# A new hand-written order on three engines for the last third of a fused decoder layer

## The chip, the cores and the metric

The kernel runs as one program on the 8 cores of one Trainium2 chip. Each core works alone on two of the 16 sequences; nothing is exchanged. The metric is device time in microseconds (us) of the slowest core. Four cores share a die: cores 0 to 3 and cores 4 to 7.

Engine names as in the profile: PE is TensorE's matmul, PEld its weight load, DVE is VectorE, ACT is ScalarE, POOL is GpSimd, SP issues the transfers.

## What is computed

One decoder layer on 16 sequences of 128 tokens of width 256, all in float32. Three residual blocks follow one another, each behind a layer norm:

```
x = x + attn(layernorm(x))       # 32 query heads, 8 key/value heads of 64, mask, a sink logit per head
x = x + xattn(layernorm(x), ctx) # 16 heads against a 64-wide latent context
x = x + ffn(layernorm(x))        # 8 experts of width 128, the top 2 of a router, silu(g) * u
```

The last block needs, per token, the router's logits, a rank of the eight experts, the weights of the best two, and for every expert `gate`, `up` and `down` products:

```
logits = router_in @ router_w.T;  probs = softmax(logits);  topw, topi = top_k(probs, 2)
a = silu(flat @ gate_w) * (flat @ up_w)
y = sum over experts of cw[e] * (a[e] @ down_w[e]) * 4
```

## The kernel before

Each core holds two sequences (`NB` = 2), 0 and 1. The heads are worked through in twelve units: units 0 to 7 are self-attention (four per sequence, eight heads each), units 8 to 11 cross-attention (8 and 9 of sequence 0, 10 and 11 of sequence 1). The cross-attention weights are folded ahead into `fold_a` (queries straight to latent queries) and `fold_n` (latents straight to the output). Then come the experts, as four pieces (sequence b, half h) of four experts each, written (0,0), (0,1), (1,0), (1,1); i = 2b + h.

A cross unit n goes through these steps, one engine each:

- PE `latent_queries` (L633), ACT copies them to SBUF (L1249);
- PE `scores` into the two `score_ps` banks (L500), DVE `peaks` takes the masked row minimum of the negated scores (L961), eight heads, and ACT `exponentials` follows (L1260), eight heads;
- DVE `inverse_sums` (L977), POOL normalises (L1453). For units 10 and 11 both work by halves of four heads, and two heads of the last half of unit 11 are normalised by DVE (`normalise_last`, L984);
- PE `turn_weights` transposes the probabilities, four at a time, into the two `turn_ps` banks (L425); ACT or DVE copies them out (L1272, L1274, L994);
- PE `weigh_values` into `pv_ps` (L538); ACT takes the high half (`take_heads`, L1280) and DVE the low half (L907);
- PE `project_out` adds into `y_ps` (L432, L434, L442).

Products with big weights are made of three: high by high, high by low, low by high. `accumulate` issues first all that needs the left operand's high half only (L432, L434), then a callback `between()`, then, behind a wait, what needs its low half (L442). With `between` another product is put inside an open accumulation.

When a sequence's cross-attention is done, DVE's `residual_and_norm` (L871 to L891) adds `y_ps` to `X`, takes the statistics, centres the tokens (`xn`, L843) and finds the inverse root in some nine small steps, each waiting on the one before. PE `turn_norm` transposes `xn`, ACT takes the high half (L1210), DVE the low half. Then for the experts: PE `logits`, `experts_gate`, `experts_up`; DVE `router` (L1045 to L1066) with one exponential on ACT (L1308); ACT `gate_tanhs` (L1313), which needs the norm's scale; DVE `gate_silu` (L1073); ACT `scale_up` (L1323), which needs the router's weights `r_cw`; the product `hidden`, on POOL for sequence 0 (L1488) and on DVE for sequence 1 (L1086); PE `turn_hidden`; ACT and DVE take its halves (`hidden_t_hi`, `hidden_t_lo`); PE `experts_out` for a half, into `pv_ps` for sequence 0 and `y_ps` for sequence 1; DVE adds it to `X` and SP stores it.

Every engine has its own instruction list, written out by hand in the order in which it is to run; an engine works strictly in that order and waits on semaphores. From unit 7 on the lists are straight calls (PE L753 to L805, DVE L1144 to L1192, ACT L1384 to L1441). `weave(chain, a, b, ...)` on DVE runs one step of a chain ahead of each of the calls `a`, `b`, and so on, then the rest; `next(chain)` runs one step. `turn_bank` and `proj_bank` give each item the bank by its place in the lists `TURNS` and `BANKS`, two banks in turn, and each writer waits until the item two places ahead of it was read.

Of the kernel before, what the change touches and what calls it, by code (L numbers as in the profile page):

```python
# [30 lines left out]
NB = BATCHES // NCORES  # L31
# [72 lines left out]
def decoder_layer(nc, x, ctx, wqkv, wout, sink, wqr_t, wkr_t, wkcq_t, wq, wkckv, wo_t, router, norm_w,  # L104
                  experts, ident, mask, rope, rope_c, tri, out):
    with ExitStack() as stack:
# [316 lines left out]
        def _(pe):  # L423
# [245 lines left out]
            def experts_up(b, half):  # L669
                i, cols = 2 * b + half, slice(half * 512, (half + 1) * 512)  # L670
                if i == 0:
                    pe.wait_ge(expert_lo, 6)
                if half == 0:
                    wait_proj_bank(pe, "up", i)
                elif b == 0:
                    pe.wait_ge(peaked, 2 * UNITS)
                else:
                    pe.wait_ge(up_read, i - 1)
                accumulate(up_bank(i)[:],
                           [([t[:, c, :] for t in xn_t[b]], [w[:, c, cols] for w in up_sb]) for c in range(DC)],  # L680
                           True, True, (xn_t_ready, 2 * NB + b + 1)).then_inc(up_done, 1)
# [94 lines left out]
            scores(10)  # L776
            project_out(8)
            weigh_values(9)
            latent_queries(3)
            project_out(9)  # L780
            scores(11)
            turn_weights(10)
            turn_norm(4)
            weigh_values(10)
            logits(0)
            experts_gate(0, 0)
            experts_gate(0, 1)
            turn_weights(11, between=lambda: experts_up(0, 0))
            project_out(10)
            weigh_values(11)  # L790
            experts_up(0, 1)
            project_out(11)
            turn_hidden(0, 0)
            experts_out(0, 0)
            turn_norm(5)
            turn_hidden(0, 1)
            logits(1)
            experts_gate(1, 0)
            experts_out(0, 1)
            experts_up(1, 0)  # L800
            experts_gate(1, 1)
            turn_hidden(1, 0)
            experts_up(1, 1)
            experts_out(1, 0, lambda: turn_hidden(1, 1))
# [4 lines left out]
        def _(dve):  # L809
# [84 lines left out]
            def weave(chain, *others):  # L894

                for other in others:
                    next(chain, None)
                    other()
                for _ in chain:
                    pass  # L900

            def steps_of(chain, count):

                return [lambda: next(chain, None)] * count
# [216 lines left out]
            for n in range(7):  # L1121
# [23 lines left out]
                for piece, i in LATE.get(n, []):  # L1145
# [24 lines left out]
            next(norm_2)  # L1170
            inverse_sums(10, 1)
            peaks(11, steps_of(norm_2, 4), middle=[lambda: next(norm_2)])
            take_tokens(4)
            weave(norm_2, nothing, lambda: take_heads(10), nothing, lambda: inverse_sums(11))
            weave(router_0, *[nothing] * 2, lambda: inverse_sums(11, 1), nothing, normalise_last, nothing,
                  lambda: take_weights(11))
            gate_silu(0, 0)
# [3 lines left out]
            weave(norm_3, *[nothing] * 3, lambda: take_hidden(0, 0), nothing, nothing, lambda: take_tokens(5), nothing,  # L1181
                 lambda: take_hidden(0, 1))
            router_1 = router(1)
            weave(router_1, *[nothing] * 7, lambda: gate_silu(1, 0))
            gate_times_up(0)
            gate_silu(1, 1)
            weigh_gates()
            take_hidden(1, 0)
            gate_times_up(1)
# [6 lines left out]
        def _(act):  # L1196
# [223 lines left out]
            exponentials(10, lambda: take_heads(9))  # L1420
            take_latent_queries(3)
            take_weights(10, both=True)
            take_tokens(4)
            exponentials(11, lambda: take_heads(10))
            gate_tanhs(0, 0)
            gate_tanhs(0, 1)
            router_exp(0)
            take_weights(11)
            scale_up(0, 0)
            take_heads(11)  # L1430
            scale_up(0, 1)
            take_hidden(0, 0)
            take_tokens(5)
            take_hidden(0, 1)
            gate_tanhs(1, 0)
            router_exp(1)
            scale_up(1, 0)
            gate_tanhs(1, 1)
# [157 lines left out]
```

## Time and profile before

| | |
|---|---|
| median of 3 runs | 156.02 us (155.58 to 156.56) |
| the profiled execution, its own time | 155.51 us |
| span of its slowest core (core 4) | 153.7 us |
| spans of all cores | 148.5 to 153.7 us |
| busy on core 4: PE, DVE, ACT, POOL | 134.6, 96.9, 99.7, 66.9 us |
| share of PE in the chain that ended last | 76% |

A row of the timeline reads: start, duration, engine, line of the program, operation, what is written and read, shape, count; in square brackets the engine's idle time before it and what ended that. Starts count from the core's first instruction. Matmuls overlap: the next group starts before the listed end of the one ahead.

### The profile page before, as it was taken

What the parts mean: (1) busy time and instruction counts of PE and PEld (TensorE: products, weight loads), DVE (VectorE), ACT (ScalarE), POOL (GpSimd) and SP (SyncE); (2) the same over time, 40 slices, a digit from 0 to 9 for tenths busy, and PEclk for the clock granted to TensorE, in tenths of its full rate; (3) what the DMA queues carried; (4) which work ended last, traced back from release to release, by engine and by line L of the source; (5) the groups of instructions that cost most, each with busy time, mean ns of one, the idle gap of its engine ahead of it and who ended that gap; (6) DMA issues with size and microseconds to landing.
All of it is one profiled execution on the core that took longest, in us unless ns stands there. A gap on an engine that the chain in (4) does not pass through costs nothing.

```text
span 153.7 us, 2990 instructions; the slowest of 8 cores (148.5 to 153.7 us)
## 1 busy us (share of the span) xinstructions
PE 134.6 (88%) x942; PEld 97.3 (63%) x942; DVE 96.9 (63%) x422; ACT 99.7 (65%) x306; POOL 66.9 (44%) x89
## 2 busy tenths in 40 slices
PE   0159869889999999999998999999998899889693
PEld 0033444558878676676867687667785577678582
DVE  0743691897296873714699153879728895478661
ACT  3023736899969697867969889596484845522420
POOL 1002040485979785953957999613022122400000
PEclk9999986999999999999999999999999779999999
DMA  3869999980059989996000000000000000000011
GB/s 102 168 190 343 292 210 223 283 323 13 0 175 244 344 314 293 286 305 237 4 0 0 0 0 4 0 2 4 0 2 0 0 0 4 0 2 0 0 36 36
DMA packets 5552, 17.07 MB, mean 111 GB/s; under 512 B 1472, under 2 KB 2368, under 8 KB 5056
## 3 DMA queue, kind: packets, MB, share of 16 engines
q1 hardware_dynamic: 5536, 16.87, 37.3%
q8 instruction: 8, 0.13, 0.3%
q14 instruction: 8, 0.07, 0.1%
HBM read 16.61 MB, written 0.26 MB: 110 GB/s over the span
## 4 chain that ended last, share of the span: by engine, by line
PE 76%; DVE 11%; DMA 5%; ACT 3%; issue 2%; POOL 1%; SPq 1%; DVEq 0%; ACTq 0%; POOLq 0%
PE turn_ps L425 11%; PE score_ps L500 8%; PE proj_ps L465 8%; PE pv_ps L538 7%; PE y_ps L432 6%; DMA stage<-in_wqkv 5%; PE y_ps L434 4%; PE y_ps L442 4%; PE proj_ps L633 4%; PE proj_ps L432 3%; PE proj_ps L442 3%; PE proj_ps L596 3%; PE proj_ps L618 3%; PE proj_ps L573 3%; DVE probs L961 2%; PE proj_ps L438 2%
## 5 line engine op out<-in xcount | busy, mean ns | idle before, releaser
L1260 ACT ACTIVATE probs<-probs,neg_peak 128x129 f32<-128x129 f32 (+1 forms) x96 | 37.3, 397 | 1.8 <-DVE neg_peak L961 1.8
L1453 POOL TENSOR_TENSOR probs<-probs,inv_sum 128x1024 f32<-128x1024 f32 (+2 forms) x16 | 23.1, 1446 | 26.4 <-DVE inv_sum L977 26.4
L1260 ACT ACTIVATION_READ_ACCUMULATOR probs<-probs,neg_peak 128x1 f32 x96 | 18.7, 195 | 0.0
L1474 POOL TENSOR_TENSOR big_w_lo<-stage,big_w_hi 128x256 fp32r<-128x256 f32 x24 | 16.7, 743 | 4.2 <-ACT big_w_hi L1202 4.2
L961 DVE CUSTOM_DVE_ANT_0 probs<-score_ps,mask_sb,probs 128x128 f32<-128x128 f32 x64 | 18.1, 348 | 0.0
L465 PE MATMUL proj_ps<-stage,xn_whole 128*128 128x512 f32 x24 | 15.7, 810 | 2.5 <-DMA stage<-in_wqkv 2.5
L425 PE MATMUL turn_ps<-ident_sb,probs 128*128 128x128 f32 x112 | 16.4, 278 | 1.3 <-DVE probs L1086 1.2
L425 PEld LDWEIGHTS turn_ps<-ident_sb,probs 128*128 128x128 f32 x112 | 12.5, 141 | 7.8 <-issue 4.4
L1463 POOL TENSOR_TENSOR roped<-rot 128x128 f32<-128x128 f32 x16 | 10.7, 686 | 14.6 <-DVE rot L930 14.5
L907 DVE TENSOR_TENSOR head_out_lo<-pv_ps,head_out_hi 128x512 fp32r<-128x512 f32 x12 | 8.2, 686 | 10.5 <-ACT head_out_hi L1280 10.4
L500 PE MATMUL score_ps<-k_t,q_t 64*128 64x128 f32 x192 | 13.9, 285 | 0.7 <-ACT q_t L1239 0.7
L500 PEld LDWEIGHTS score_ps<-k_t,q_t 64*128 64x128 f32 x192 | 11.6, 187 | 3.5 <-issue 2.0
L1202 ACT ACTIVATE big_w_hi<-stage 128x1024 fp32r<-128x1024 f32 x12 | 12.4, 1052 | 2.0 <-DMA stage<-in_wqkv 2.0
L1474 POOL TENSOR_TENSOR wout_lo<-stage,wout_hi 128x256 fp32r<-128x256 f32 x16 | 11.2, 732 | 4.1 <-ACT wout_hi L1202 4.1
L930 DVE SCALAR_TENSOR_TENSOR rot<-proj_ps,ln_also,rope_sb 128x256 f32<-128x256 f32 x16 | 7.0, 478 | 8.6 <-ACT roped L1228 8.6
L465 PEld LDWEIGHTS proj_ps<-stage,xn_whole 128*128 128x128 f32 x24 | 5.9, 265 | 9.5 <-issue 9.5
L1280 ACT ACTIVATE head_out_hi<-pv_ps 128x512 fp32r<-128x512 f32 x12 | 7.1, 595 | 4.3 <-PE pv_ps L538 4.3
L907 DVE TENSOR_TENSOR big_w_lo<-stage,big_w_hi 128x1024 fp32r<-128x1024 f32 x6 | 8.2, 1360 | 1.8 <-ACT big_w_hi L1202 1.8
L1274 ACT ACTIVATE probs_t<-turn_ps 128x512 f32<-128x512 f32 x12 | 7.1, 594 | 2.8 <-PE turn_ps L425 2.6
L432 PE MATMUL y_ps<-wout_hi,head_out_hi 128*128 128x256 f32 x32 | 8.7, 305 | 0.0
L538 PE MATMUL pv_ps<-probs_t,v_n 128*64 128x512 f32 x32 | 8.6, 615 | 0.0
L425 PE MATMUL turn_ps<-ident_sb,roped 128*128 128x128 f32 x40 | 6.5, 285 | 2.1 <-POOL roped L1463 1.8
(159 smaller groups left out, 299.7 us busy)
## 6 DMA issues: line engine op xcount, KB each, us to landing
stage<-in_wqkv SPq DMA_DIRECT2D x6, 512.0 KB, 9.3
stage<-in_experts SPq DMA_DIRECT2D x6, 512.0 KB, 12.4
stage<-in_wout SPq DMA_DIRECT2D x4, 512.0 KB, 10.5
wq_sb<-in_wq SPq DMA_DIRECT2D x2, 1024.0 KB, 6.9
wo_sb<-in_wo_t SPq DMA_DIRECT2D x1, 2048.0 KB, 14.8
wkcq_sb<-in_wkcq_t SPq DMA_DIRECT2D x2, 768.0 KB, 18.4
wqr_sb<-in_wqr_t SPq DMA_DIRECT2D x1, 768.0 KB, 14.4
wkr_sb<-in_wkr_t SPq DMA_DIRECT2D x1, 512.0 KB, 19.8
```

The lines of the kernel that those rows point to most:

```text
L425: return nc.tensor.transpose(dst, src, ident_sb[:])
L432: nc.tensor.matmul(ps, left[0], right[0], start=start and i == 0, stop=False)
L442: last = nc.tensor.matmul(ps, left[1], right[0], start=False, stop=stop and i == len(pairs) - 1)
L465: last = nc.tensor.matmul(proj_bank("proj", b, seq)[:], xn_whole[:, c, :], chunk[:, c, :], start=c == 0, stop=c == DC - 1)
L500: last = nc.tensor.matmul(score_ps[j][:, m * P:(m + 1) * P], queries_of(n)[rows_j, m, :], k_t[b][rows_j, u, :], start=True, stop=True)
L538: last = nc.tensor.matmul(pv_ps[j * HD:(j + 1) * HD, :], values, probs_t[j][:], start=True, stop=True)
L907: return nc.vector.tensor_tensor(dst, whole, hi.bitcast(F32), ALU.subtract)
L961: last = nc.vector.tensor_tensor_reduce(out=rows[buf][:, h, 1:P + 1], in0=score_ps[half][:, i * P:(i + 1) * P], in1=(mask_sb if masked els ...
L1202: nc.scalar.activation(split_place(k)[0], place, ACT.Copy).then_inc(w_hi, 1)
L1260: last = nc.scalar.activation(rows[buf][:, h, 0:count], rows[buf][:, h, 1:1 + count], ACT.Exp, bias=neg_peak[:, buf, h:h + 1], scale=-1.0, ...
L1453: last = nc.gpsimd.tensor_tensor(probs[n % 4][:, part, :], probs[n % 4][:, part, :], inv_sum[:, n % 4, part][:, :, None].to_broadcast([P, ...
L1474: last = nc.gpsimd.tensor_tensor(lo[:, cols], landing(k)[0][:, cols], hi[:, cols].bitcast(F32), ALU.subtract)
```

## The change

The work stays the same; two copies change engines: the first half of unit 10's transposed probabilities is copied by DVE where ACT did both halves, and for unit 11 ACT copies both where DVE did the first. PE's, DVE's and ACT's lists are put in another order from unit 9 on; POOL's and SP's stay. `experts_up` gets the callback of `accumulate`. PE now opens two accumulations for other products: `project_out(11)` runs inside `experts_up(0, 1)`, and `turn_hidden(1, 0)` inside `experts_out(0, 1)`; `scores(11)` goes between the two halves of `turn_weights(10)`. Two earlier insertions are gone (`experts_up(0, 0)` inside `turn_weights(11)`, `turn_hidden(1, 1)` inside `experts_out(1, 0)`).

```diff
-            def experts_up(b, half):
+            def experts_up(b, half, between=nothing):
...
-                           True, True, (xn_t_ready, 2 * NB + b + 1)).then_inc(up_done, 1)
+                           True, True, (xn_t_ready, 2 * NB + b + 1), between).then_inc(up_done, 1)
... PE
             scores(10)
+            weigh_values(9)
             project_out(8)
-            weigh_values(9)
+            project_out(9)
             latent_queries(3)
-            project_out(9)
-            scores(11)
-            turn_weights(10)
             turn_norm(4)
-            weigh_values(10)
+            turn_weights(10, between=lambda: scores(11))
             logits(0)
             experts_gate(0, 0)
+            weigh_values(10)
+            experts_up(0, 0)
             experts_gate(0, 1)
-            turn_weights(11, between=lambda: experts_up(0, 0))
+            turn_weights(11)
             project_out(10)
             weigh_values(11)
-            experts_up(0, 1)
-            project_out(11)
+            experts_up(0, 1, lambda: project_out(11))
             turn_hidden(0, 0)
+            turn_norm(5)
             experts_out(0, 0)
-            turn_norm(5)
-            turn_hidden(0, 1)
             logits(1)
             experts_gate(1, 0)
-            experts_out(0, 1)
+            turn_hidden(0, 1)
+            experts_gate(1, 1)
             experts_up(1, 0)
-            experts_gate(1, 1)
-            turn_hidden(1, 0)
             experts_up(1, 1)
-            experts_out(1, 0, lambda: turn_hidden(1, 1))
+            experts_out(0, 1, lambda: turn_hidden(1, 0))
+            turn_hidden(1, 1)
+            experts_out(1, 0)
             experts_out(1, 1)
... DVE
             norm_2, router_0 = residual_and_norm(2), router(0)
-            next(norm_2)
+            for _ in range(4):
+                next(norm_2)
             inverse_sums(10, 1)
-            peaks(11, steps_of(norm_2, 4), middle=[lambda: next(norm_2)])
             take_tokens(4)
-            weave(norm_2, nothing, lambda: take_heads(10), nothing, lambda: inverse_sums(11))
-            weave(router_0, *[nothing] * 2, lambda: inverse_sums(11, 1), nothing, normalise_last, nothing,
-                  lambda: take_weights(11))
-            gate_silu(0, 0)
+            take_weights(10)
+            peaks(11, steps_of(norm_2, 8))
+            weave(norm_2, nothing, lambda: inverse_sums(11))
+            next(router_0)
+            next(router_0)
+            inverse_sums(11, 1)
+            take_heads(10)
+            normalise_last()
+            weave(router_0, *[nothing] * 4, lambda: gate_silu(0, 0))
             gate_silu(0, 1)
             take_heads(11)
             norm_3 = residual_and_norm(3)
-            weave(norm_3, *[nothing] * 3, lambda: take_hidden(0, 0), nothing, nothing, lambda: take_tokens(5), nothing,
-                 lambda: take_hidden(0, 1))
-            router_1 = router(1)
-            weave(router_1, *[nothing] * 7, lambda: gate_silu(1, 0))
+            weave(norm_3, *[nothing] * 4, lambda: take_hidden(0, 0), lambda: take_tokens(5))
+            weave(router(1), *[nothing] * 6, lambda: take_hidden(0, 1), lambda: gate_silu(1, 0))
+            gate_silu(1, 1)
             gate_times_up(0)
-            gate_silu(1, 1)
             weigh_gates()
+            gate_times_up(1)
             take_hidden(1, 0)
-            gate_times_up(1)
... ACT
-            exponentials(10, lambda: take_heads(9))
+            take_heads(9)
+            exponentials(10, nothing)
             take_latent_queries(3)
-            take_weights(10, both=True)
             take_tokens(4)
-            exponentials(11, lambda: take_heads(10))
+            take_weights(10)
+            exponentials(11, nothing)
+            take_heads(10)
             gate_tanhs(0, 0)
             gate_tanhs(0, 1)
+            take_weights(11, both=True)
             router_exp(0)
-            take_weights(11)
+            take_heads(11)
             scale_up(0, 0)
-            take_heads(11)
             scale_up(0, 1)
             take_hidden(0, 0)
             take_tokens(5)
+            gate_tanhs(1, 0)
             take_hidden(0, 1)
-            gate_tanhs(1, 0)
             router_exp(1)
+            gate_tanhs(1, 1)
             scale_up(1, 0)
-            gate_tanhs(1, 1)
```

PE around the norm of sequence 0 (`y_ps<-ident_sb,xn` is `turn_norm(4)`, `pv_ps` is `weigh_values(10)`, `turn_ps` with `probs` is `turn_weights(10)`, `score_ps` is `scores(11)`):

```order
-L500 MATMUL score_ps<-k_t,q_t 128x128 x8
-L425 MATMUL turn_ps<-ident_sb,probs 128x128 x8
 L425 MATMUL y_ps<-ident_sb,xn 128x128 x2
-L538 MATMUL pv_ps<-probs_t,latents 64x512 x2
+L425 MATMUL turn_ps<-ident_sb,probs 128x128 x4
+L500 MATMUL score_ps<-k_t,q_t 128x128 x8
+L425 MATMUL turn_ps<-ident_sb,probs 128x128 x4
```

The transposed norm comes ahead of unit 11's scores and of unit 10's transposes, the scores stand between the two halves of these, and unit 10's weighing has gone to a place behind the first gate product.

PE at the transposes of unit 11 (here `proj_ps` and `score_ps` are the gate and up products of sequence 0). First before, then changed:

```order
L425 MATMUL turn_ps<-ident_sb,probs 128x128 x4
L432 MATMUL proj_ps<-big_w_hi,xn_t_hi 128x512
L434 MATMUL proj_ps<-big_w_lo,xn_t_hi 128x512
L432 MATMUL proj_ps<-big_w_hi,xn_t_hi 128x512
L434 MATMUL proj_ps<-big_w_lo,xn_t_hi 128x512
L442 MATMUL proj_ps<-big_w_hi,xn_t_lo 128x512 x2
L425 MATMUL turn_ps<-ident_sb,probs 128x128 x4
```

```order
L434 MATMUL score_ps<-big_w_lo,xn_t_hi 128x512
L442 MATMUL score_ps<-big_w_hi,xn_t_lo 128x512 x2
L425 MATMUL turn_ps<-ident_sb,probs 128x128 x8
L432 MATMUL y_ps<-fold_n_hi,head_out_hi 128x256
L434 MATMUL y_ps<-fold_n_lo,head_out_hi 128x256
```

The up product no longer parts the two halves; nothing of PE's now stands between them.

PE at the first transposes for sequence 1's experts, changed (`pv_ps` is `experts_out(0, 1)`, the two `turn_ps` rows are `turn_hidden(1, 0)` and `turn_hidden(1, 1)`, `y_ps` is `experts_out(1, 0)`):

```order
L432 MATMUL pv_ps<-big_w_hi,hidden_t_hi 128x256
L434 MATMUL pv_ps<-big_w_lo,hidden_t_hi 128x256
L425 MATMUL turn_ps<-ident_sb,probs 128x128 x4
L442 MATMUL pv_ps<-big_w_hi,hidden_t_lo 128x256 x4
L425 MATMUL turn_ps<-ident_sb,probs 128x128 x4
L432 MATMUL y_ps<-big_w_hi,hidden_t_hi 128x256
L434 MATMUL y_ps<-big_w_lo,hidden_t_hi 128x256
```

Before, `turn_hidden(1, 0)` stood between `experts_gate(1, 1)` and `experts_up(1, 1)`; now all four gate and up products and eight of twelve matmuls of `experts_out(0, 1)` come ahead of it.

## Rows read from the trace of the kernel before

**Rows 1.** The cores' view, the slowest core: span, mean granted clock.
```profile
core 4: 153.7 us, clock 0.978
```

**Rows 2.** Timeline of PE, core 4, where it waits, and the end.
```profile
116.26 1.41 PE L425 MATMUL turn_ps<-ident_sb,probs 128*128 128x128 f32 x8
118.14 0.44 PE L425 MATMUL y_ps<-ident_sb,xn 128*128 128x128 f32 x2 [0.47 <-DVE xn L843]
118.51 1.08 PE L538 MATMUL pv_ps<-probs_t,latents 128*64 128x512 f32 x4
...
120.29 0.27 PE L432 MATMUL y_ps<-router_w_hi,xn_t_hi 128*128 128x8 f32 x1 [0.70 <-DVE xn_t_lo L907]
...
134.41 0.39 PE L432 MATMUL pv_ps<-big_w_hi,hidden_t_hi 128*128 128x256 f32 x1 [0.69 <-ACT hidden_t_hi L1332]
...
137.43 0.27 PE L432 MATMUL y_ps<-router_w_hi,xn_t_hi 128*128 128x8 f32 x1 [0.50 <-DVE xn_t_lo L907]
...
145.20 0.66 PE L425 MATMUL turn_ps<-ident_sb,probs 128*128 128x128 f32 x4 [1.21 <-DVE probs L1086]
...
148.10 0.66 PE L425 MATMUL turn_ps<-ident_sb,probs 128*128 128x128 f32 x4
...
149.44 0.39 PE L432 MATMUL y_ps<-big_w_hi,hidden_t_hi 128*128 128x256 f32 x1 [0.21 <-ACT hidden_t_hi L1332]
...
150.50 0.64 PE L442 MATMUL y_ps<-big_w_hi,hidden_t_lo 128*128 128x256 f32 x4
```

**Rows 3.** The same view, rows that give the lengths of PE's steps.
```profile
107.08 1.04 PE L425 MATMUL turn_ps<-ident_sb,probs 128*128 128x128 f32 x8
108.05 1.16 PE L500 MATMUL score_ps<-k_t,q_t 64*128 64x128 f32 x16
...
125.41 0.60 PE L425 MATMUL turn_ps<-ident_sb,probs 128*128 128x128 f32 x4
125.76 0.48 PE L432 MATMUL proj_ps<-big_w_hi,xn_t_hi 128*128 128x512 f32 x1
...
127.25 0.60 PE L425 MATMUL turn_ps<-ident_sb,probs 128*128 128x128 f32 x4
...
131.71 0.28 PE L432 MATMUL y_ps<-fold_n_hi,head_out_hi 128*128 128x256 f32 x1
...
133.13 0.60 PE L425 MATMUL turn_ps<-ident_sb,probs 128*128 128x128 f32 x4
```

**Rows 4.** Windows: stretch, length, PE busy (x), granted clock, DMA.
```profile
119.00:120.00 1.00, 0.59 (x4) 1.00 0.00 0
...
122.00:123.00 1.00, 1.00 (x3) 0.50 0.00 0
```

**Rows 5.** Timeline of PE, core 0: unit 9's transposes, `turn_hidden(1, 1)`.
```profile
104.90 1.04 PE L425 MATMUL turn_ps<-ident_sb,probs 128*128 128x128 f32 x8
...
144.65 0.66 PE L425 MATMUL turn_ps<-ident_sb,probs 128*128 128x128 f32 x4
```

**Rows 6.** Timeline of DVE, core 4.
```profile
118.33 0.16 DVE L884 RECIPROCAL root_var<-root_var 128x1 f32<-128x1 f32 x1
...
133.33 0.42 DVE L871 TENSOR_TENSOR X<-y_ps,X 128x256 f32<-128x256 f32 x1 [1.69 <-PE y_ps L442]
...
134.47 0.35 DVE L843 TENSOR_SCALAR xn<-X,ln_mv 128x256 f32<-128x256 f32 x1
```

**Rows 7.** The chain that ended last, core 4: start, share of the chain, what.
```profile
119.36 0.27 DVE probs L961
```

**Rows 8.** Groups from 107 to 154 us: busy, mean ns, idle before.
```profile
L1260 ACT ACTIVATE probs<-probs,neg_peak 128x128 f32<-128x128 f32 x16 | 6.2, 389 | 1.8 <-DVE neg_peak L961 1.8
```

**Rows 9.** Timelines of ACT and POOL, core 4: scaling and gating of piece (0,0).
```profile
128.44 1.13 ACT L1323 ACTIVATE stage<-proj_ps,r_cw 128x128 f32<-128x128 f32 x4
...
129.71 1.28 POOL L1488 TENSOR_TENSOR probs<-probs,stage 128x512 f32<-128x512 f32 x1 [4.27 <-ACT stage L1323]
```

**Rows 10.** Windows, all engines with counts, then clock, DMA share, GB/s.
```profile
50.00:60.00 10.00, 10.00 (x85) 7.50 (x84) 6.33 (x29) 8.49 (x29) 6.65 (x10) 1.00 0.94 326
```

## Prediction

> **What bounds the kernel now.** I read the cores' view first: core 4 ends last at 153.7 us [rows 1]. The profiled execution took 155.51 us, so 1.8 us lie around that span; the median of the three runs, 156.02 us, stands 0.5 above it. The chain of waits is three quarters PE. So the question for each edit is only: does PE wait less?
>
> From unit 9's transposes at 107.08 [rows 3] to the end of the last product (150.50 + 0.64 = 151.14) [rows 2] PE takes 44.1 us. In brackets in rows 2 stand its idle times: 0.47 before `turn_norm(4)`, 0.70 before `logits(0)`, 0.69 before `experts_out(0, 0)`, 0.50 before `logits(1)`, 1.21 before `turn_hidden(1, 0)`, 0.21 before the last product: 3.78 together. One wait hides inside a group: the eight transposes at 116.26 take 1.41 us where the same eight at 107.08 take 1.04 [rows 2, 3], so 0.37 for POOL's second half. What follows PE's last matmul (a residual add and the store) the change leaves alone.
>
> The clock costs something too. Core 4 is granted 1.00 from 119 to 120 with PE 0.59 busy, and 0.50, the 1.2 GHz level, from 122 to 123 with PE fully busy [rows 4]. Core 0, without this fall, takes 144.65 - 104.90 = 39.75 us from unit 9's transposes to `turn_hidden(1, 1)` [rows 5]; core 4 takes 148.10 - 107.08 = 41.02 [rows 2, 3]. The fall costs 1.27.
>
> **The change, walked through.** PE does the same matmuls, so I lay its new list out with lengths taken from start to start [rows 3]: eight transposes 0.97, four 0.35, a gate or up product 1.49 (125.76 to 127.25), a projection 1.42. Scores are 1.1 and a weighing is 1.0, from their rows less the overlap [rows 2, 3]. No queue of POOL or SP is edited.
>
> *Unit 9 to the logits.* `weigh_values(9)` goes ahead of both projections. Its copies were ready before scores 10 ended, so it starts at 109.2, ACT's `take_heads(9)` is done at 110.9 ahead of the exponentials, and the second projection ends at 113.2 and not 115.2. DVE's residual starts then; in rows 6 `xn` begins 1.14 after `X` and lasts 0.35, so `xn` is there at 114.7. PE, which meanwhile makes `latent_queries(3)`, reaches `turn_norm(4)` at 115.0: the 0.47 goes. POOL's second half of unit 10 now begins at about 115.0 and ends at 116.05, while PE makes scores 11 (115.75 to 116.85) between the two transposes: the 0.37 goes. The price is that scores 11 end 0.6 later than before. The low half of the norm is ready at 116.45 and PE asks at 117.2: the 0.70 goes. Taken away here: 1.54.
>
> *To unit 11's transposes.* DVE starts `peaks(11)` at 117.0, later by 0.5, and now eight root steps are woven into it. Eight peaks at 0.27 are 2.2 [rows 7]; a woven step costs from nothing (it fills a wait) to 0.16 (the reciprocal) [rows 6], with ten small instructions of this kind 0 to 1.6. I take 1.3, near the upper end, since they stand in one engine's line: done at 120.5. ACT's eight exponentials at 0.39 [rows 8] then end at 122.2; `take_heads(10)` is now queued behind all eight and `normalise_last` behind that, which DVE ends at 123.8. PE has meanwhile logits, `experts_gate(0, 0)`, the weighing, `experts_up(0, 0)`, `experts_gate(0, 1)` and four transposes, up to 123.65, and waits 0.2. Behind this wait stands all of PE's list. The norm's scale is ready at 120.7, no longer late for the tanhs.
>
> *Sequence 0's experts.* The projection and weighing run to 126.8, then `experts_up(0, 1)` opens. `take_heads(11)` on ACT (to 127.5) is covered by its first four matmuls, so `project_out(11)` goes in at 127.8 and ends at 129.25; the rest of the up product ends at 129.7. Scaling begins at 127.5, behind `take_heads(11)`: 1.13 on ACT and 1.28 on POOL [rows 9] give `hidden` at 130.0, and PE waits 0.3 less the tail of the matmul ahead. `turn_norm(5)` is late next: `X` at 129.3 makes `xn` at 130.8, a wait of 0.15. ACT's second scaling waited for the whole up product and so holds `hidden_t_hi` until 131.5: 0.3 more. So 0.69 is replaced by some 0.6. The 0.50 before `logits(1)` is covered by `experts_out(0, 0)`, which now stands between.
>
> *Sequence 1's experts.* PE goes from 131.55 through that product, logits, `experts_gate(1, 0)`, four transposes, three more gate and up products and eight matmuls of `experts_out(0, 1)`, to 140.95. Before, `xn` to the first hidden transposes took 145.20 - 134.47 = 10.7 us [rows 2, 6]. Now `xn` starts at 130.45, which gives 141.2 by that row; step by step, through DVE's root and router chain and ACT's scaling, I get 140.7. The 1.21 shrinks to between 0 and 0.25; I take 0.1. `turn_hidden(1, 1)` follows only 0.9 us later, and DVE needs two products of 0.7 for it (weigh, multiply): 0.25. The last two products then run without waiting: the 0.21 goes.
>
> **The sum.** Idle taken away 3.78 + 0.37 = 4.15. Idle left or new: 0.2 + 0.6 + 0.1 + 0.25 = 1.15. Net 3.0. To this comes the tail that each gap had shown: four transposes are listed with 0.60 but let the next group start after 0.35, and after three of the gaps this 0.25 is now covered, 0.75. With the clock's 1.27, if it doesn't fall again, 5.0. The walk itself ends at 145.7 against 151.14, 5.4; I take 5.1. Bounds: 1.6 us less if the woven steps and the late `take_heads(10)` hold PE up by all that they can, 0.4 more if PE finds the walk's tightest values. The profiled 155.51 becomes 150.4; against the median I forecast **150.9 us**.
>
> A page speaks against counting on the clock. Core 4's clock fell after a stretch in which PE was broken up by short waits (0.59 busy) [rows 4], and the new list has one such stretch, 129.7 to 131.6. The Trainium skill, "TensorE: Matmul & The Clock Gate", section "A second HAM failure mode: psum-queue depth-cycling", says that short idle times between groups of matmuls can make the clock go back and forth, the cost being paid between bursts. By it the fall would only move and the time would be 152.2, against 150.9 if what rows 5 show of core 0 holds for all; rows 4 agree with the rule as far as one fall goes.
>
> **The rivals.**
>
> 1. *The clock falls all the same*, on the core that ends last, after the thinner stretch at 130 or elsewhere. For it: rows 4, and that one core in eight is enough. Against it: before, the waits from 133.7 to 137.4 and the 1.21 at 144 [rows 2] are as thin and core 4 loses 1.27 only once. Price 1.27: 152.2. Chance 0.25.
>
> 2. *The front gives nothing.* Waits at the transposes of unit 11 take the place of those removed, because peaks, exponentials, `take_heads(10)`, `normalise_last` are in series on two engines. It decides once DVE ends `normalise_last` later than 125.3, 1.5 after my 123.8. Price 1.54: 152.5. Chance 0.15.
>
> 3. *Slower.* After the thin stretch the clock falls and stays at 1.2 GHz. PE has 16 us of work to go there. At half the clock each us can lose at most 0.5, so to eat 5.1 and 1.6 more it must last at least 13.4 us: 157.6 from there on, and at most 167 if it lasts to the end. Against it: from 50 to 60 PE is busy without a break and has clock 1.00 [rows 10], and the new list is denser than the old. Chance 0.04.
>
> 4. *Both 1 and 2, with one more hand-over late* by about 1.5: 150.9 + 1.3 + 1.5 + 1.5 = 155.2, which is no change. Chance 0.06.
>
> **Numbers.** Forecast as it stands 0.50, own range 150.0 to 151.7. About 1% is what a measurement of this kernel can tell from no change. Faster by more holds for the forecast, rivals 1 and 2: 0.90, less 0.02 for their worst ends; same 0.08; slower 0.04. The range reaches from 149.3 (0.4 from the walk's tightest values and the 1.15 of idle that I leave) to 153.6 (rival 2 at its bound with the clock's fall in part).
>
> **What would show it.** Right: no idle time before `turn_norm(4)`, `logits(0)` and `logits(1)`; at most 0.3 between unit 11's two halves of transposes; `turn_norm(5)` and `experts_out(0, 0)` each with a short wait; the first hidden transposes of sequence 1 about 34 us after unit 9's transposes (38.1 before); clock 1.00 from 107 on. Wrong: PE waiting for DVE's `probs` or `head_out_lo` at unit 11, a long wait for ACT's `stage`, or a clock of 0.50 behind the transposes of piece (0,0).

## The result and the profile after

The changed kernel takes 150.53 us (median of 4 runs, 149.64 to 150.71) where the kernel before, on the same chip, takes 155.80: a ratio of 0.964 (0.959 to 0.970). Run a second time (e9 below), beside its own runs of the kernel before, it took 150.72, a ratio of 0.972 (0.966 to 0.977). Executions in which the cores of one die ran longer at a lower clock, which happens to any kernel now and then, are left out of all medians and ratios here. The forecast was 150.9 with a range of 149.3 to 153.6. The profiled execution took 149.64 us. In the cores' view the slowest core and the fastest one:

```profile
core 5: 145.0 us, clock 1.000
core 7: 147.8 us, clock 0.988
```

Core 7 is the one to compare with core 4 before, 153.7 us [rows 1]. PE on core 7, from unit 9's transposes to the last product (start, duration, what; in brackets the idle time before it and its releaser):

```profile
106.74 1.04 PE L425 MATMUL turn_ps<-ident_sb,probs 128*128 128x128 f32 x8
...
114.52 0.40 PE L425 MATMUL y_ps<-ident_sb,xn 128*128 128x128 f32 x2
...
116.46 0.66 PE L425 MATMUL turn_ps<-ident_sb,probs 128*128 128x128 f32 x4
116.88 0.25 PE L432 MATMUL y_ps<-router_w_hi,xn_t_hi 128*128 128x8 f32 x1
...
123.05 1.04 PE L425 MATMUL turn_ps<-ident_sb,probs 128*128 128x128 f32 x8
...
129.68 0.66 PE L425 MATMUL turn_ps<-ident_sb,probs 128*128 128x128 f32 x4 [0.16 <-POOL probs L1492]
130.64 0.44 PE L425 MATMUL y_ps<-ident_sb,xn 128*128 128x128 f32 x2 [0.30 <-DVE xn L842]
131.24 0.39 PE L432 MATMUL pv_ps<-big_w_hi,hidden_t_hi 128*128 128x256 f32 x1 [0.17 <-ACT hidden_t_hi L1334]
...
140.42 0.60 PE L425 MATMUL turn_ps<-ident_sb,probs 128*128 128x128 f32 x4
140.77 0.72 PE L442 MATMUL pv_ps<-big_w_hi,hidden_t_lo 128*128 128x256 f32 x4
...
141.62 0.66 PE L425 MATMUL turn_ps<-ident_sb,probs 128*128 128x128 f32 x4
...
144.50 0.64 PE L442 MATMUL y_ps<-big_w_hi,hidden_t_lo 128*128 128x256 f32 x4
```

Where rows 2 have six waits, three short ones are left. `turn_norm(4)` (114.52), `logits(0)` (116.88), `logits(1)` and the first hidden transposes of sequence 1 (140.42) have no bracket. Unit 11's eight transposes (123.05) take 1.04, as long as a group that never waits. One wait has no bracket because a matmul's listed end covers it: `turn_hidden(1, 1)` starts 141.62 - 140.77 = 0.85 behind the four matmuls ahead, which need only 0.56 (shown with experiment e10), so 0.29. All of this section takes 144.50 + 0.64 - 106.74 = 38.40 us; before it took 44.06 [rows 2, 3].

The clock, row PEclk of the page (granted clock in tenths, 40 slices of the span):

```profile
PEclk9999996999999999999999999999999999999999
```

Two windows of core 7 (stretch, length, busy times of PE, PEld, DVE, ACT and POOL, then the granted clock and DMA):

```profile
130.00:131.00 1.00, 0.70 (x6) 0.30 (x3) 0.76 (x4) 1.00 (x4) 0.16 (x1) 1.00 0.00 0
131.00:132.00 1.00, 0.83 (x7) 0.76 (x7) 0.78 (x3) 0.50 (x2) 1.00 (x1) 1.00 0.00 0
```

The only dip, the 6 in the seventh slice (22 to 26 us), belongs to the first third of the kernel. The fall of rows 4 is gone on every core of this execution, and the thin stretch at 130 left the clock at 1.00.

### The profile page after: what moved, and what is told of

It is laid out like the page before. It is cut to its first block, busy times and chain, and to the rows that moved or that the text cites. A ratio compares the mean times of both kernels' runs of the same rounds, so it can differ in the third digit from the quotient of the medians.

```text
span 147.8 us, 2990 instructions; the slowest of 8 cores (145.0 to 147.8 us)
## 1 busy us (share of the span) xinstructions
PE 132.0 (89%) x942; PEld 96.0 (65%) x942; DVE 95.7 (65%) x422; ACT 99.4 (67%) x306; POOL 67.1 (45%) x89
## 4 chain that ended last, share of the span: by engine, by line
PE 76%; DVE 10%; DMA 5%; ACT 3%; issue 2%; POOL 1%; SPq 1%; DVEq 0%; ACTq 0%; POOLq 0%
PE turn_ps L425 11%; PE score_ps L500 8%; PE pv_ps L538 8%; PE proj_ps L465 8%; PE y_ps L432 6%; DMA stage<-in_wqkv 5%; PE y_ps L442 5%; PE y_ps L434 5%; PE proj_ps L633 4%; PE proj_ps L432 3%; PE proj_ps L596 3%; PE proj_ps L618 3%; PE proj_ps L573 3%; PE proj_ps L442 3%; PE proj_ps L438 2%
## 5 line engine op out<-in xcount | busy, mean ns | idle before, releaser
L1478 POOL TENSOR_TENSOR big_w_lo<-stage,big_w_hi 128x256 fp32r<-128x256 f32 x24 | 16.7, 734 | 4.2 <-ACT big_w_hi L1204 4.2
```

Source lines behind the costliest of these rows:

```text
L1478: last = nc.gpsimd.tensor_tensor(lo[:, cols], landing(k)[0][:, cols], hi[:, cols].bitcast(F32), ALU.subtract)
```

## The experiments

What is compared is PE's own section in the profiled execution of each kernel: A, from unit 9's transposes to the first hidden transposes; B, from there to the end of the last product. Among cores with an undisturbed clock these two lengths agree within 0.08 us, on most within 0.02, whichever core starts late or early, so they resolve what a ratio of whole runs, with its interval of about 1%, can't. The column "falls" counts the cores whose clock falls to the lower level in this section.

| kernel | A | B | A + B | falls | median, ratio (interval) |
|---|---|---|---|---|---|
| before | 24.76, with fall 26.0 | 18.02 | 42.78, with fall 44.0 | 3 of 8 | 155.80 |
| changed | 22.94 | 15.46 | 38.40 | 0 | 150.53, 0.964 (0.959 to 0.970) |
| e1 front only | 22.94 | 18.12 | 41.06 | 0 | 152.99, 0.985 (0.981 to 0.989) |
| e2 tail only | 24.77, with fall 26.0 | 15.82 | 40.6, with fall 41.8 | 3 of 8 | 152.97, 0.986 (0.983 to 0.990) |
| e3 up closed | 22.93 | 15.45 | 38.38 | 0 | 149.8, 0.967 (0.964 to 0.971) |
| e4 out closed | 22.93 | 16.02 | 38.96 | 0 | 150.43, 0.971 (0.966 to 0.975) |
| e5 filler | 24.76 | 18.02 | 42.78 | 0 | 154.7, 0.994 (0.992 to 0.996) |
| e7 weigh first | 25.33, with fall 28.2 | 18.02 | 43.35, with fall 46.2 | 3 of 8 | 157.73, 1.014 (1.009 to 1.019) |
| e8 two swaps | 22.94 | 15.90 | 38.83 | 0 | 150.87, 0.970 (0.965 to 0.974) |
| e9 changed again | 22.94 | 15.47 | 38.41 | 0 | 150.72, 0.972 (0.966 to 0.977) |
| e10 weigh only | 22.93 | 15.16 | 38.10 | 0 | 149.34, 0.960 (0.956 to 0.963) |
| e11 pieces | 22.93 | 15.75 | 38.68 | 0 | 149.51, 0.962 (0.957 to 0.966) |
| e12 ScalarE swap | 22.94 | 16.27 | 39.20 | 0 | 150.40, 0.967 (0.962 to 0.971) |

e9 is the changed kernel once more. I had expected its ratio within 0.004 of the first, 0.964, and it came 0.008 away, while its section is the same to 0.01 us: so far do ratios wander from one set of runs to the next.

### The two halves of the change (e1, e2)

e1 keeps the new lists up to the first hidden transposes and puts the old tail behind them. PE's part of the edit against the changed kernel (DVE's and ACT's tails go back likewise):

```diff
             turn_hidden(0, 0)
-            turn_norm(5)
             experts_out(0, 0)
+            turn_norm(5)
+            turn_hidden(0, 1)
             logits(1)
...
-            experts_out(0, 1, lambda: turn_hidden(1, 0))
-            turn_hidden(1, 1)
-            experts_out(1, 0)
+            experts_out(1, 0, lambda: turn_hidden(1, 1))
```

> The new lists up to project_out(11) and take_heads(11), the old ones from turn_hidden(0, 0) on. Theory: the gains of the two parts are separate and add up. From unit 9's transposes to the first hidden transposes the kernel before took 129.66 - 104.90 = 24.76 us on core 0 (no clock fall), the changed one 129.68 - 106.74 = 22.94, so the front is worth 1.8 us, and if the late clock fall goes with the front's waits 1.3 more on the core that ends last: about 152.7 us beside 155.8, ratio 0.980. Rival: the front only brings work forward that then waits for the late part, as the new tail was made for it: ratio 0.99 or above.

e2 is the reverse, the old front with the new tail.

> The old lists up to project_out(11) and take_heads(11), the new ones from turn_hidden(0, 0) on. Theory: the tail is worth (147.68 - 129.66) - (145.14 - 129.68) = 2.6 us by the same rows, the late clock fall stays: 153.2 us, ratio 0.983, and mean clocks of 0.978 still appear. Rival: without the new front DVE and ACT reach the hidden stage late and the new tail waits as the old one did: ratio 0.99 or above.

Measured: the front alone is worth 24.76 - 22.94 = 1.82 us in A, of which the old tail behind it gives back 0.10 in B, and removes the clock's fall; the tail alone is worth 18.02 - 15.82 = 2.20. Together they give 1.82 + 2.56. The missing 0.36 is a dependence between the halves: with the old front PE waits much longer for the norm of sequence 1, as its timeline on core 0 in e2 shows, against 0.30 in the changed kernel.

```profile
131.03 0.44 PE L425 MATMUL y_ps<-ident_sb,xn 128*128 128x128 f32 x2 [1.15 <-DVE xn L843]
```

The front's 1.8 is as expected; of the tail 2.6 was expected and 2.2 came. The ratios of the whole runs, 0.985 and 0.986, lie between the theory's (0.980 and 0.983) and the rival's (0.99), so it is the lengths that decide.

### The first piece of the front alone (e7)

The kernel before, with PE's weighing of unit 9 and ACT's `take_heads(9)` moved forward and DVE's list left as it was:

```diff
-            project_out(8)
             weigh_values(9)
-            latent_queries(3)
+            project_out(8)
             project_out(9)
+            latent_queries(3)
...
-            exponentials(10, lambda: take_heads(9))
+            take_heads(9)
+            exponentials(10, nothing)
```

> The kernel before, with only the first piece of the new front: on PE weigh_values(9), project_out(8), project_out(9), latent_queries(3), on ACT take_heads(9) ahead of the exponentials of unit 10; DVE's list is as before. Theory: the piece alone gives nothing, because DVE still works the norm's statistics between unit 11's peaks, and these wait for scores 11, which come 0.5 us later with the queries: from unit 9's transposes to the first hidden transposes 24.9 to 25.3 us (24.76 before), ratio 1.00 to 1.003. Rival: the earlier residual is the gain by itself, 0.5 us or more of the 1.8 shows up: 24.3 or less.

Measured: 1.4% slower, where at most 0.3% was expected. On the cores without a fall section A is 25.3 to 25.4, at the upper end of what was expected; the rest is the clock's. PE's timeline on core 2:

```profile
116.45 1.16 PE L500 MATMUL score_ps<-k_t,q_t 64*128 64x128 f32 x16 [0.69 <-ACT q_t L1249]
...
119.43 0.44 PE L425 MATMUL y_ps<-ident_sb,xn 128*128 128x128 f32 x2 [0.80 <-ACT probs_t L1274]
...
121.57 0.27 PE L432 MATMUL y_ps<-router_w_hi,xn_t_hi 128*128 128x8 f32 x1 [0.70 <-DVE xn_t_lo L907]
```

Windows of the same core, PE's busy time first, the clock behind POOL's:

```profile
122.00:123.00 1.00, 1.00 (x5) 1.00 (x6) 0.72 (x3) 1.00 (x6) 0.00 (x0) 0.50 0.00 0
...
127.00:128.00 1.00, 1.00 (x4) 0.67 (x3) 0.56 (x3) 0.00 (x0) 0.00 (x0) 0.50 0.00 0
```

Of the old waits only the 0.37 inside unit 10's transposes went (the eight take 1.09, not 1.41). The 0.47 before `turn_norm(4)` became 0.80 (DVE ends `xn` at 119.37, as its statistics still stand behind scores 11, and ACT ends the copy named in the bracket at 119.38), the 0.70 stayed, and scores 11 now wait 0.69 for ACT's latent queries. Where the clock falls it stays down longer: 28.2 - 25.3 = 2.9 us lost, and not 1.3 (0.50 is the 1.2 GHz level, still granted at 127). The same move that opens the new front is a loss as long as the other lists don't follow.

### The clock (e5)

The kernel before, with three products of zeros into a free bank in the gap of 0.70 before `logits(0)`, behind the wait for that bank, and nothing else:

```diff
             weigh_values(10)
+            wait_proj_bank(pe, "gate", 0)
+            for _ in range(FILLERS):
+                nc.tensor.matmul(gate_bank(0)[:, 0:P], no_mask[:], no_mask[:], start=True, stop=True)
             logits(0)
```

> The kernel before, with three matmuls of zeros (0.11 us a row, two rows each, about 0.7 us) put on PE in the 0.70 us in which it waits ahead of logits(0); their output is overwritten by the next product. Nothing is moved. Theory: the late clock fall comes from the broken-up stretch ahead of logits(0), and filled up it comes less often or not at all, while the stretch from unit 9's transposes to the end keeps its 42.8 us on cores without a fall. Then fewer cores than 6 in 16 show 26.0 instead of 24.8 us from unit 9's transposes to the first hidden transposes, and the time falls by 0 to 1.3 us. Rival: the fall hangs on something else (the transposes and the norm's wait ahead of it, or chance), and as many cores show it: ratio 1.00.

PE's timeline on core 3 (L788 is the filler, recorded as six):

```profile
115.94 1.08 PE L539 MATMUL pv_ps<-probs_t,latents 128*64 128x512 f32 x4
116.95 0.94 PE L788 MATMUL proj_ps<-no_mask 128*128 128x128 f32 x6
117.71 0.27 PE L433 MATMUL y_ps<-router_w_hi,xn_t_hi 128*128 128x8 f32 x1
```

Measured: sections A and B are within 0.02 us those of an undisturbed core before on six cores (on two A is 0.06 longer), so the filler cost nothing and hid no wait; no core's clock fell in this section, and the kernel is 0.6% faster (ratio 0.994, 0.992 to 0.996). Without the filler 9 of 24 cores fall (before, e2, e7). At that rate none in 8 would be chance once in some 43 times. The mean clocks of the other executions say it more strongly. A core with both falls, the early one at about 22 us and this one, reads 0.978 (core 4 before [rows 1]); cores of the profiled executions before and of e5 with one of them read 0.986 or more. In e5's set of runs 26 of 112 cores of the kernel before read 0.978, and with the filler none of 96 reads below 0.986. So the fall hangs on that gap. With the new front the clock falls in PE's section on none of the 72 cores of nine profiled executions; by mean clocks one core in 280 reads 0.977 (in e9, an execution whose course in time was not kept, so where that clock fell is open).

The thin stretch ahead of the old fall held PE 0.59 busy [rows 4]; the new one at 130 holds 0.70 and 0.83 and nothing followed. The rule of the Trainium skill, "TensorE: Matmul & The Clock Gate", section "A second HAM failure mode: psum-queue depth-cycling", that short idle times between groups of matmuls can make the clock go back and forth, agrees with before, e5 and e7, and what it would have made of the stretch at 130 did not come.

### The two opened accumulations (e3, e4)

e3 closes `experts_up(0, 1)` again:

```diff
-            experts_up(0, 1, lambda: project_out(11))
+            experts_up(0, 1)
+            project_out(11)
```

> The changed kernel, with project_out(11) after experts_up(0, 1) and not inside it. Theory: opening the product hides the copies of unit 11's heads; with the whole product ahead, 1.4 us, the copies (ready 0.8 us after the weighing) are hidden as well, and what changes is order alone: project_out(11) ends 0.5 later, so turn_norm(5) comes 0.5 later, but ACT's second scaling starts 0.9 earlier. PE waits 0.3 to 0.5 more ahead of experts_out(0, 0), and time rises by 0.2 to 0.5 us, ratio to the kernel before 0.966 to 0.968. Rival: the opening is what the gain hangs on, 1 us or more is lost, ratio 0.972 or above.

Measured 38.38: this opening is worth nothing, and what I had expected, a loss of some tenths, missed. The core 4 timeline of PE has one wait at the norm in place of the two of 0.30 and 0.17:

```profile
129.93 0.44 PE L425 MATMUL y_ps<-ident_sb,xn 128*128 128x128 f32 x2 [0.72 <-DVE xn L843]
```

The projection ends later, so does `xn`, and `turn_norm(5)` waits 0.72 instead of 0.30; but the up product ends earlier, ACT scales piece (0,1) earlier (21.4 us after unit 9's transposes and not 22.8), and `experts_out(0, 0)` follows `turn_norm(5)` by 0.19 us (at 130.12), where in the changed kernel it follows by 0.60 (130.64 to 131.24). What one hand-over loses the next gives back.

e4 closes `experts_out(0, 1)`:

```diff
-            experts_out(0, 1, lambda: turn_hidden(1, 0))
+            turn_hidden(1, 0)
+            experts_out(0, 1)
             turn_hidden(1, 1)
```

> The changed kernel, with turn_hidden(1, 0) ahead of experts_out(0, 1) and not inside it. Theory: hidden(1, 0) is ready at 140.2 on the profiled core and PE would ask for it at 139.5, so it waits 0.75 us, part of which comes back because turn_hidden(1, 1) is then no longer late (0.15): 0.5 to 0.75 us slower than the changed kernel, ratio to the kernel before 0.968 to 0.970. Rival: it is DVE's chain to hidden(1, 1) at 141.56 that sets the end whatever stands where: no more than 0.2 us, ratio 0.966.

Measured 38.96, 0.56 more, with the wait back where it was expected (PE, core 4):

```profile
139.78 0.66 PE L425 MATMUL turn_ps<-ident_sb,probs 128*128 128x128 f32 x4 [0.66 <-DVE probs L1086]
```

### What is left: two swaps, and a collision (e8 to e12)

e8 goes after two of the waits that are left, the 0.17 before `experts_out(0, 0)` (ACT's list, second part of the edit) and the 0.29 before `turn_hidden(1, 1)` (DVE's, first part):

```diff
+            weigh_gates()
             gate_times_up(0)
-            weigh_gates()
...
-            scale_up(0, 1)
             take_hidden(0, 0)
             take_tokens(5)
+            scale_up(0, 1)
```

> The changed kernel with two swaps more: ACT takes the first hidden half and the tokens ahead of the second scaling of sequence 0, and DVE weighs the last gates in the 0.75 us in which it waits for ACT's scaled up product. Theory: hidden_t_hi is then there at 24.2 and not 24.4 us after unit 9's transposes, so experts_out(0, 0) starts right behind turn_norm(5), 0.25 us earlier; hidden(1, 1) is ready 0.7 earlier and turn_hidden(1, 1) stops waiting (0.13): 38.0 to 38.15 us from unit 9's transposes to the end in place of 38.40. Rival: hidden(1, 0), which hangs on the router's chain, is the next to be late and takes all of it: 38.35 or more.

Measured 38.83, slower than the changed kernel by 0.43 where 0.3 of gain was expected. PE waits for DVE's product; DVE's root chain is late, because one small instruction in it takes 1.20 us. PE on core 4 in e8:

```profile
138.66 0.66 PE L425 MATMUL turn_ps<-ident_sb,probs 128*128 128x128 f32 x4 [0.74 <-DVE probs L1085]
```

DVE, same core:

```profile
130.33 1.20 DVE L831 SCALAR_TENSOR_TENSOR root_guess<-root_fix,root_guess 128x2 f32<-128x2 f32 x1
```

POOL, same core:

```profile
130.23 1.28 POOL L1492 TENSOR_TENSOR probs<-probs,stage 128x512 f32<-128x512 f32 x1 [3.05 <-ACT stage L1325]
```

In the changed kernel, also core 4, the two don't meet. DVE:

```profile
130.93 0.20 DVE L885 TENSOR_SCALAR root_var<-root_var,ln_mv 128x1 f32<-128x1 f32 x1
...
132.03 0.16 DVE L831 SCALAR_TENSOR_TENSOR root_guess<-root_fix,root_guess 128x2 f32<-128x2 f32 x1
```

POOL:

```profile
129.89 1.28 POOL L1492 TENSOR_TENSOR probs<-probs,stage 128x512 f32<-128x512 f32 x1 [1.22 <-ACT stage L1325]
```

The instruction works on two numbers per partition, reads two tensors in SBUF, and ends (131.53) when POOL's product does (131.51). ACT's swap moved that product onto the root chain: counted from unit 9's transposes it starts at 25.9 in e8 and at 24.1 in the changed kernel, and `root_guess` at 26.0 and 26.3. The theory from this: a DVE instruction with two SBUF inputs can't do its work while such a POOL instruction runs. e10, e12 and e11 test it: each swap alone, then both with the POOL product cut in four.

> The changed kernel with only one of the two swaps: DVE's weigh_gates ahead of gate_times_up(0) (hidden(1,0)). In the run with both swaps the stage for hidden(1,0) was ready at 137.81 and DVE could start it at 137.91, so the swap costs hidden(1,0) 0.1 at most, while the 0.7 us weighing no longer stands between the two products. Theory (collision explains the whole loss of the two-swap run): ScalarE's order is untouched, so GpSimd's product (0,1) stays where it was, the root chain is not stretched, and PE takes 38.25 to 38.35 us from unit 9's transposes to its end (38.40 before this edit), the wait before turn_hidden(1,1) gone. Rival (the weighing's place made part of the loss): 38.5 or more, with a wait before turn_hidden(1,0).

> The changed kernel with only the other swap: ScalarE's take_hidden(0,0) and take_tokens(5) ahead of scale_up(0,1). Theory (collision): experts_out(0,0) starts right behind turn_norm(5), GpSimd's product (0,1) moves to 130.2 on top of the root chain, root_guess again takes 1.2 instead of 0.16, and turn_hidden(1,0) waits 0.7 to 0.8. PE takes 38.8 to 39.0 us, since the weighing now stands again between the two products as well. Rival (the loss of the two-swap run came from the weighing): 38.2 to 38.3.

```diff
-                nc.gpsimd.tensor_tensor(hidden[half], gate_s[half], up_w[half], ALU.mult).then_inc(hidden_first, 1)
+                for c in range(0, 4 * P, width):
+                    cols = slice(c, c + width)
+                    last = nc.gpsimd.tensor_tensor(hidden[half][:, cols], gate_s[half][:, cols], up_w[half][:, cols],
+                                                   ALU.mult)
+                last.then_inc(hidden_first, 1)
```

(`width` is 512 for piece (0,0) and 128 for (0,1).)

> The run with both swaps, with one thing added: GpSimd's product for piece (0,1), 128x512 in one instruction of 1.28 us, is cut into four of 128x128. Theory (a small VectorE instruction that reads two SBUF tensors waits until the GpSimd instruction that is running has ended): root_guess, 1.20 us before, can wait for one piece only, some 0.3 to 0.45, and a few later steps may each wait for another piece; the root chain is late by 0.3 to 0.7 and not by 1.04, the wait of 0.74 before turn_hidden(1,0) shrinks to 0 to 0.4, and PE takes 38.1 to 38.5 us against 38.83. Rival (the long root_guess has another cause, such as its own queue of semaphores, or GpSimd's product as a whole slows VectorE in proportion): the chain stays late by 1.0 or more, PE 38.8 or more.

e12: the loss comes with ACT's swap alone. Its 39.20 is above the range I gave, by 0.2: the collision's wait of 0.74 and the one for the weighing come one behind the other, the second now listed with 0.20. DVE, core 4:

```profile
130.54 1.21 DVE L831 SCALAR_TENSOR_TENSOR root_guess<-root_fix,root_guess 128x2 f32<-128x2 f32 x1
```

PE, core 4:

```profile
138.88 0.66 PE L425 MATMUL turn_ps<-ident_sb,probs 128*128 128x128 f32 x4 [0.74 <-DVE probs L1085]
140.21 0.66 PE L425 MATMUL turn_ps<-ident_sb,probs 128*128 128x128 f32 x4 [0.20 <-DVE probs L1085]
```

e11: the same steps now wait for pieces, and none for the whole. DVE, core 4:

```profile
130.33 0.38 DVE L832 SCALAR_TENSOR_TENSOR root_guess<-root_fix,root_guess 128x2 f32<-128x2 f32 x1
130.75 0.80 DVE L828 SCALAR_TENSOR_TENSOR root_fix<-root_guess,root_half 128x1 f32<-128x1 f32 x2
131.58 0.38 DVE L832 SCALAR_TENSOR_TENSOR root_guess<-root_fix,root_guess 128x2 f32<-128x2 f32 x1
```

POOL, core 4:

```profile
130.25 1.70 POOL L1496 TENSOR_TENSOR probs<-probs,stage 128x128 f32<-128x128 f32 x4 [3.06 <-ACT stage L1326]
```

`root_guess` takes 0.38, not 1.20; the chain is late by 0.89 (0.22 + 0.45 + 0.22 above the usual 0.16, 0.35, 0.16) and not by 1.04, and PE's wait shrinks from 0.74 to 0.58. `root_guess` fell where the theory put it (0.3 to 0.45), so the length of the long instruction follows that of the POOL instruction that it meets. But the chain (0.3 to 0.7 expected) and PE's 38.68 (38.1 to 38.5 expected) lie between the theory's range and the rival's: the pieces together run 1.70 us and hold up three steps in a row. Cutting is therefore no cure; keeping the two apart is.

e10 is the better version: DVE's weighing stands ahead of both products, and PE, core 1, goes from the last four matmuls of `experts_out(0, 1)` straight to `turn_hidden(1, 1)`, 138.08 - 137.52 = 0.56:

```profile
137.16 0.60 PE L425 MATMUL turn_ps<-ident_sb,probs 128*128 128x128 f32 x4
137.52 0.72 PE L442 MATMUL pv_ps<-big_w_hi,hidden_t_lo 128*128 128x256 f32 x4
138.08 0.60 PE L425 MATMUL turn_ps<-ident_sb,probs 128*128 128x128 f32 x4
```

PE's section is 38.10 us, 0.30 less than in the changed kernel, where I had expected 0.05 to 0.15: I had taken the wait for the 0.13 between listed ends and starts, and start to start it was 0.29. The time, 149.34 us with a ratio of 0.960, beats the kernel before. Against the changed kernel's two ratios (0.964, 0.972) it is the lowest, but 0.30 us is 0.2%, so that it beats this one too is shown by PE's section and not by the times.

## Why the prediction came out as it did

By the steps of the prediction, each time counted from unit 9's transposes (107.08 there, 106.74 here); DVE's and ACT's rows of core 7 are these:

```profile
112.94 0.42 DVE L870 TENSOR_TENSOR X<-y_ps,X 128x256 f32<-128x256 f32 x1 [0.67 <-PE y_ps L442]
...
116.74 0.35 DVE L960 CUSTOM_DVE_ANT_0 probs<-score_ps,no_mask,ln_also 128x128 f32<-128x128 f32 x1
...
119.70 0.34 DVE L960 CUSTOM_DVE_ANT_0 probs<-score_ps,no_mask,ln_also 128x128 f32<-128x128 f32 x1
...
122.85 0.42 DVE L983 TENSOR_TENSOR probs<-probs,inv_sum 128x256 f32<-128x256 f32 x1
...
139.54 0.69 DVE L1085 TENSOR_TENSOR probs<-probs,stage 128x512 f32<-128x512 f32 x1 [0.75 <-ACT stage L1325]
140.15 0.69 DVE L1093 TENSOR_TENSOR probs<-probs,r_cw 128x512 f32<-128x512 f32 x1
140.87 0.69 DVE L1085 TENSOR_TENSOR probs<-probs,score_ps 128x512 f32<-128x512 f32 x1
```

```profile
121.25 0.39 ACT L1262 ACTIVATE probs<-probs,neg_peak 128x128 f32<-128x128 f32 x1
...
121.64 0.58 ACT L1282 ACTIVATE head_out_hi<-pv_ps 128x512 fp32r<-128x512 f32 x1
```

| step | predicted | measured |
|---|---|---|
| residual of sequence 0 starts | 6.1 | 6.20 |
| PE at `turn_norm(4)` | 7.9 | 7.78 |
| PE at `logits(0)` | 10.1 | 10.14 |
| peaks of unit 11 start, end | 9.9, 13.4 | 10.00, 13.3 |
| exponentials of unit 11 end | 15.1 | 14.90 |
| `normalise_last` ends | 16.7 | 16.53 |
| PE at the first hidden transposes | 22.9 | 22.94 |
| PE at `experts_out(0, 0)` | 24.5 | 24.50 |
| PE at sequence 1's first hidden transposes | 33.9 | 33.68 |
| end of the last product | 38.6 | 38.40 |

**Front.** Right in its idle times: 0.37, 0.47 and 0.70 are gone, 1.54, and e1 shows that they are the front's. A fourth wait went with them that the prediction had not counted, since core 4 didn't have it: there the fallen clock had made PE late. On core 0, whose clock didn't fall, unit 11's second four transposes waited before for `normalise_last`, which ends at 123.66 (PE and DVE of core 0, before):

```profile
122.05 0.48 PE L432 MATMUL proj_ps<-big_w_hi,xn_t_hi 128*128 128x512 f32 x1
...
123.81 0.63 PE L425 MATMUL turn_ps<-ident_sb,probs 128*128 128x128 f32 x4
```

```profile
123.25 0.41 DVE L984 TENSOR_TENSOR probs<-probs,inv_sum 128x256 f32<-128x256 f32 x1
```

From start to start the product ahead takes 1.76 there and 1.49 on core 4 (125.76 to 127.25) [rows 3]: 0.27. One step missed: the wait of 0.2 at unit 11's second four transposes didn't come. `normalise_last` ended 0.2 earlier than forecast, since eight peaks with their woven steps took 3.3 us, not 3.5 (1.1 for the steps, 1.3 forecast); PE got there at 16.66 (123.05 + 0.35), 0.13 after it. The chain that rival 2 rests on was in time, but barely.

**Sequence 0's experts.** The forecast waits were 0.3 less a tail, 0.15 and 0.3; measured 0.16, 0.30 and 0.17, together 0.63 for "some 0.6". That inserting `project_out(11)` would matter was not shown: e3 has the same end without it.

**Sequence 1's experts.** The forecast 0.1 before the first transposes came out as 0, since DVE's product, ready at 33.5, was ahead of PE; the 0.25 before `turn_hidden(1, 1)` as 0.29, by the mechanism named, weigh and multiply one behind the other (rows 140.15 and 140.87), and e10 takes it away. e4 gives the opened `experts_out(0, 1)` 0.56.

**The sum.** Idle left is 0.63 + 0.29 = 0.92, 1.15 forecast, so of the idle time that was counted 3.23 net went, not 3.0. The lengths say 42.78 - 38.40 = 4.38 without the clock, 1.15 more. Of this 0.27 is the fourth wait. The other 0.88 is in no bracket: tails of matmuls that a gap had laid bare, and small costs of going from one kind of matmul to another (`project_out(8)` and `project_out(9)` take 2.93 side by side, 109.81 to 112.74 on core 7; before, apart, 1.61 and 1.59, from 109.14 and 113.57 on core 4). For it I had put 0.75, so that term was nearly right. The term that was mis-sized is the clock's: 1.27 is core 4 less core 0, and core 0 waits 0.27 where core 4 does not, so the fall itself costs 1.54. The gain of the section is 4.38 + 1.28 = 5.66 (44.06 - 42.78 = 1.28 is the fall as the sections show it); I took 5.1, between a sum of 5.0 and a walk of 5.4. The whole run showed 5.3 at the median and 155.51 - 149.64 = 5.9 in the profiled executions. That the median came within 0.4 us of the forecast is in part luck: PE's section gave 0.56 more than forecast, and the median of whole runs gained less than the section.

**The rivals.** Rival 1 (the clock falls all the same) did not happen on any core of the profiled execution, and e5 shows what the fall had hung on. Rival 2 needed `normalise_last` to end at 18.2; it ended 1.7 us before that. Rival 3, lasting half clock, has one relative: e7, where the fall costs twice as much and the kernel is slower than before. Rival 4 needed both 1 and 2 and fell with them.

## What to carry to other kernels

Walk the new order through with start-to-start lengths of the old trace, engine by engine: here that put ten hand-overs within 0.3 us, and it showed that the first piece of a reordering can lose (1.4% in e7) where the three lists together win 2.8 to 3.6% (e9 and the first set of runs). Take the waits from start to start, since brackets leave out the tail of the matmul ahead (0.25 us behind transposes), and count them on a core whose clock did not fall too: a fall can cover a wait, here 0.27 us. Price a gap by what the clock does after it as well: three matmuls on zeros in a gap of 0.70 us gained 0.6%. Before moving an instruction on GpSimd, or what releases it, look at which small VectorE steps it will then lie on top of.

## What the runs showed of the hardware

**A VectorE instruction with two inputs in SBUF waits for the GpSimd instruction that is running, for all that is left of it (both read SBUF here).** `root_guess`, 128x2, took 1.20 us instead of 0.16 beside a product of 1.28 us (e8, e12) and 0.38 beside one of a quarter of the size (e11). A step with one tensor input was not held up: in the changed kernel `root_var` at 130.93 took 0.20 while the product of 129.89 ran to 131.17, and it takes 0.20 in e8 too, where no product runs beside it. The Trainium skill, "SBUF — State Buffer", section "Who interferes with whom", states that a VectorE instruction with two SBUF inputs contends with a GpSimd instruction that reads SBUF, and that the shared ports are an exclusive lock, which whoever issues first holds for the whole instruction. The trace agrees in both lengths.

**The clock's fall is short and comes after the thin stretch, not in it.** Before, PE's section was 1.2 to 1.3 us longer on the cores concerned, in e7 2.8 to 2.9, and a filler of three matmuls in the gap, listed with 0.94 us, avoided it. Why only some cores fall, with the same list and the same gaps, the runs leave open.
